# Probability-value products issued as two 64-column halves in a two-layer gated cross-attention and expert kernel

### What does this kernel compute?

```python
# layer 0
logits = jnp.einsum('bshd,bzhd->bhsz', qry, key)
mask = jnp.triu(jnp.ones((S, Z), dtype=logits.dtype)) * MASK_VAL
logits = logits - mask
attn = jax.nn.softmax(logits, axis=-1)
out = jnp.einsum('bhsz,bzhd->bshd', attn, val).reshape(B, S, F)
...
# layer 1
scores = jnp.einsum('bshd,bthd->bhst', qh, kh) * scale
scores = scores + mask[:, None, :, :] * jnp.asarray(-1000000000.0, scores.dtype)
attn = jax.nn.softmax(scores, axis=-1)
out = jnp.einsum('bhst,bthd->bhsd', attn, vh)
```

### What does the change do?

Each product of probabilities and values becomes two: one with the first 64 token columns of the stationary operand, written to partitions 0 to 63, and one with the other 64, written to partitions 64 to 127. The moving operand, the PSUM bank and the semaphores stay as they are.

```diff
+H64 = P // 2
...
                         for k in range(HG):
                             h = (u % 2) * 8 + g * HG + k if L == 0 else g * HG + k
-                            ins = pe.matmul(ps[:, 6, h * (d + 1):(h + 1) * (d + 1)], pt_sb[g][:, k, :],
-                                            vaug[:, h * (d + 1):(h + 1) * (d + 1)], start=True, stop=True)
+                            for t in range(2):
+                                rows = slice(t * H64, (t + 1) * H64)
+                                ins = pe.matmul(ps[rows, 6, h * (d + 1):(h + 1) * (d + 1)], pt_sb[g][:, k, rows],
+                                                vaug[:, h * (d + 1):(h + 1) * (d + 1)], start=True, stop=True)
                     ins.then_inc(A["av_ps", L], 1)
```

### What does the profiler show before the change?

One profiled execution on the slowest core, in us unless ns is written; L12 is line 12 of the kernel. 1 busy time (PEld: TensorE's weight loads), 2 busy tenths in 40 slices (PEclk: granted clock), 3 DMA queues, 4 the chain that ended last, 5 costly groups with the idle time before them and its releaser, 6 DMA issues.

```text
span 1118.8 us, 24415 instructions
## 1 busy us (share of the span) xinstructions
PE 1007.5 (90%) x6840; PEld 891.8 (80%) x6841; DVE 641.7 (57%) x1874; ACT 461.0 (41%) x1088; POOL 310.0 (28%) x523
## 2 busy tenths in 40 slices
PE   4999999999999964999999999958999999929995
PEld 3788888888888854999999999837888888827774
DVE  2667777777777643333323333136899989745552
ACT  1344444444444412444454444413444434306663
POOL 3111212212221131222222223110133323235774
PEclk9999999999999956999999999979999999758998
DMA  6112211123111004110111101021122221032331
GB/s 189 51 51 77 93 59 59 59 70 102 64 59 50 11 24 113 39 33 30 38 34 38 33 29 32 5 78 34 50 68 68 68 65 59 20 91 80 101 104 37
DMA packets 57099, 66.10 MB, mean 59 GB/s; under 512 B 12894, under 2 KB 50903, under 8 KB 57056
## 3 DMA queue, kind: packets, MB, share of 16 engines
q1 hardware_dynamic: 48176, 46.77, 14.3%
q0 software_dynamic: 6816, 16.86, 4.2%
q10 hardware_dynamic: 2064, 1.98, 0.6%
HBM read 45.69 MB, written 21.72 MB: 60 GB/s over the span
## 4 chain that ended last, share of the span: by engine, by line
PE 71%; DVE 14%; issue 7%; POOL 2%; ACT 2%; DMA 1%; DVEq 1%; ACTq 1%; SPq 0%; POOLq 0%
PE ps L947 16%; PE ps L958 15%; PE ps L778 10%; PE ps L755 7%; PE ps L724 5%; PE ps L764 4%; PE ps L736 2%; DVE scratch L1062 2%; PE ps L797 2%; PE ps L739 2%; DVE scratch L1058 2%; DVE scratch L1034 2%; PE ps L822 2%; PE ps L933 1%; PE ps L810 1%
## 5 line engine op out<-in xcount | busy, mean ns | idle before, releaser
L947 PEld LDWEIGHTS ps<-scratch 128*128 128x128 f32 x1560 | 186.4, 195 | 17.3 <-issue 8.2
L947 PE MATMUL ps<-scratch 128*128 128x128 f32 x1560 | 193.3, 280 | 3.9 <-ACT scratch L663 3.0
L778 PEld LDWEIGHTS ps<-scratch 77*128 77x128 f32 x1536 | 189.0, 197 | 6.0 <-DVE scratch L1076 1.6
L778 PE MATMUL ps<-scratch 77*128 77x17 f32 (+1 forms) x1536 | 185.1, 267 | 1.0 <-DVE scratch L1076 0.5
L958 PE MATMUL ps<-w2sb,scratch 128*128 x780 | 185.0, 384 | 0.5 <-ACT scratch L671 0.5
L958 PEld LDWEIGHTS ps<-w2sb,scratch 128*128 128x128 f32 x780 | 142.2, 190 | 22.6 <-issue 1.8
L671 ACT ACTIVATE scratch<-ps,b1T 128x128 f32<-128x128 f32 x390 | 109.4, 379 | 115.7 <-PE ps L958 115.5
L420 POOL TENSOR_TENSOR scratch<-scratch,eps 128x1 f32<-128x1 f32 (+1 forms) x142 | 26.6, 187 | 415.9 <-DVE scratch L1014 143.2
L755 PE MATMUL ps<-scratch 128*128 128x308 f32 x384 | 124.9, 450 | 8.4 <-DVE scratch L1034 6.0
L552 ACT ACTIVATE scratch<-ps 77x512 f32<-77x512 f32 x192 | 103.5, 589 | 48.8 <-PE ps L764 47.7
L1318 DVE TENSOR_SCALAR scratch<-scratch 128x256 f32<-128x256 f32 x78 | 32.3, 414 | 152.2 <-PE ps L933 139.4
(11 more groups left out here) (141 smaller groups left out, 1301.5 us busy)
## 6 DMA issues: line engine op xcount, KB each, us to landing
scratch<-slot_rows SPq DMA_DIRECT2D x78, 129.0 KB, 2.1
w1sb<-in_L_ffn_w_dram SPq DMA_DIRECT2D x16, 512.0 KB, 4.4
w2sb<-in_L_ffn_w_dram SPq DMA_DIRECT2D x16, 512.0 KB, 5.2
xres<-in_x_dram SPq DMA_DIRECT2D x16, 256.0 KB, 5.0
xres<-x_between_layers SPq DMA_DIRECT2D x16, 256.0 KB, 2.7
scratch<-in_ctx_dram SPq DMA_DIRECT2D x32, 77.0 KB
w1sb<-in_L_ffn_W_dram SPq DMA_DIRECT2D x16, 128.0 KB, 2.1
w2sb<-in_L_ffn_W_dram SPq DMA_DIRECT2D x16, 128.0 KB, 2.1
```

Of the source, the lines that this page charges most:

```text
L778: ins = pe.matmul(ps[:, 6, h * (d + 1):(h + 1) * (d + 1)], pt_sb[g][:, k, :], vaug[:, h * (d + 1):(h + 1) * (d + 1)], start=True, stop=True)
L947: ins = pe.matmul(ps[:, 2 * r + n // 4, (n % 4) * P:(n % 4 + 1) * P], w1_tile[:, k, n * P:(n + 1) * P], f_xT[:, k, :], start=(k == 0), sto ...
```

### How fast was the old version?

| | before |
|---|---|
| time, median of 2 runs | 1122.99 us |
| span of the profiled execution | 1118.8 us |
| TensorE matmul busy (PE) | 1007.5 us, 90% |
| TensorE weight load busy (PEld) | 891.8 us, 80% |
| VectorE busy (DVE) | 641.7 us, 57% |
| ScalarE busy (ACT) | 461.0 us, 41% |
| TensorE's part of the chain that ended last | 71% |

### Faster or slower?

Change in run time: -2.6%.

The kernel after the change takes 1092.1 us, the median of two runs (1089.27 and 1094.92), against 1122.99 us. The medians are 30.9 us apart; the ratio is put at 0.9737, 95% interval 0.9706 to 0.9768, so the kernel is 2.6% faster. The lines are shifted: the products are L778 before and L781 after.

What follows compares the result with a forecast made beforehand. TensorE was taken to bound attention. Two half loads were to cost the old 106 ns, adding nothing, and entering and leaving half-wide tiles 15 us on the kernel before, 1122.99 us: 1138 us, range 1070 to 1190.

Steps and rivals of the forecast that it cites:

- What bounds attention: In both attention stages: TensorE, busy 93 to 96%, a product pair every 106 ns, paced by loading 128 token columns.
- The step that failed: Probability-value products: half a load costs about 53 ns, so two halves cost the old 106 ns, no gain, no loss.
- The sum built on it: Whole kernel: no change from the loads plus 15 us for entry and exit of half-wide tiles, giving 1138 us.
- That half a load takes half the time: Weight loads of the products: at 0.86 ns per column, a 64-column load costs about 53 ns.
- the direction forecast: Whole kernel: 1138 us, slower; chances 0.38 slower by over 2%, 0.32 within 2%, 0.30 faster by over 2%.
- Entry and exit: Around each of 96 units: 192 changes to or from half-wide tiles, up to 31 us exposed, half taken, 15 us.
- The rival named for the other side: Products: both halves load at once, 82 us saved, less 30 for changes and 7 for VectorE; 1078 us, chance 30%.
- The third way: Products: halves lose load-matmul overlap, each pair some 80 ns instead of 53; 83 us slower, near 1205 us, chance one in ten.

### Why was the prediction wrong?

**The main cause.** The second half of each product goes to another position of TensorE's array, and weight loads to two positions overlap. With the two halves at their own positions a pair of load and matmul starts every 29 ns on average: two start 6 or 7 ns apart, and the next two 58 ns after them. With the same instructions, but both halves written to partitions 0 to 63 (in all batches but the first), every 59 ns. The first kernel takes 1092.1 us, the second 1142.9 us, where the kernel before takes 1123.0 and 1119.6 us in the same comparisons.

**What bounds attention** was read rightly: TensorE, and within it the pace of loading 128 columns of probabilities for 17 or 33 columns of values, 106 ns a pair over a unit. A unit of the kernel before takes 1.86 us with 17 value columns and 1.87 with 33. The loads were what the change acted on.

**The step that failed** is that two halves cost the old 106 ns, no gain and no loss. At their own positions they cost 2 x 29 = 58 ns. The step took the load records' length by columns (153 ns for 77, 197 ns for 128) as a cost that adds up in a row. The record of a 64-column load is 139 ns long in the kernel after, where one starts every 29 ns: a record's length says nothing of how many run side by side. That half a load takes half the time was right for one position, 58 ns against 112 between most starts. That the two halves come one after the other was an assumption that no trace of the kernel before bore on, given more weight than the case of two loads at once. The sum built on it, 15 us slower at 1138 us, comes near another kernel: with both halves on one position the time was 1142.9 us against 1119.6. The range of 1070 to 1190 us held the measured 1092.1 us, but the direction forecast was the wrong one.

**Entry and exit**, that is the change between products of 128 and of 64 columns at both ends of each unit of 128 tokens by 8 heads, were put at 15 us. Thirty-two pairs at 29 ns are 0.93 us against sixteen at 107 ns, 1.71 us, a gain of 0.78 us a unit; the timeline shows 0.58 net. So 0.20 us a unit is lost, 0.09 of it at entry, and 96 units make 19 us. That term was about right in size. The Trainium skill, TensorEngine Tiling (Array Packing), Key Properties, says that a change of the tiling mode drains TensorE; the 0.20 us a unit agree with that, though they do not show the mechanism.

**The rival named for the other side**, both halves loading at once, was the right mechanism, with a chance of only 30% and a time of 1078 us. Its terms as read from the traces: 75 us from the stream instead of 82 (96 x 0.78), 19 us for entry and exit instead of 30, and 26 us of new waits instead of 7. The last is what was mis-sized most. 75 - 19 - 26 = 30 us, against 30.9 measured. The same page of the Trainium skill says that different tiles can execute weight loads and matmuls in parallel; the 29 against 59 ns agree for loads in two column positions.

**Where the rest of the gain went.** The products also covered work of VectorE. While TensorE ran a unit of them, VectorE built the masked keys of the next batch (1.6 us, two operations); at 1.86 us the products nearly hid that, at 1.11 us they do not, and the scores then wait 0.84 us. Over the run this wait grows from 6.0 to 20.9 us. Another, of the transposes of the routed rows for their norm, grows from 6.5 to 17.2 us. With 51 us of mask additions left out on VectorE, the first was still 16.0 us and whole and halved products were 34.8 us apart instead of 30.9, so the total load of VectorE is at most a small part of the cause. With one of the two key operations left out, the wait fell to 3.0 us and the ratio to the kernel before from 0.9737 to 0.9579, which is 17.7 us. The same cut was not made in the kernel before, where this wait is only 6.0 us. So the first wait is shown by an experiment; that the second grows for the same reason is read from the traces alone.

**The third way**, loads that lose all overlap at 80 ns a pair, did not happen even with both halves on one position (59 ns).

### What carries over to other kernels?

Where the pace of TensorE is that of loading a wide stationary operand for a narrow moving one, it can pay to split the columns of the stationary operand over two positions of the array and to alternate between them: the pace here went from 106 ns per 128 columns to 2 x 29 ns. Alternate finely: with four heads in a row on each position the pace was 39 ns instead of 29, and the kernel's ratio to the kernel before was 0.9817 instead of 0.9737. Before counting on the gain, look at what the shortened work stood in front of: a wait on another engine that it just covered can come back. Here it was the round trip that had to be shortened, not VectorE's load in general.

### What did the runs show of the hardware that was not expected?

- Sixteen pairs of a 64-column load and a matmul on one position take as long as thirty-two on two positions, 1.11 us: leaving the second halves out gave 1093.9 us, ratio 0.9757, against 0.9737 with them.
- In the kernel before, the starts of 128-column loads are mostly 112 ns apart; on one position those of 64-column loads are 58 or 59 ns apart. So the half costs 2 to 3 ns more than half of the whole. Whether each load has a fixed part, of some 5 ns by these two figures, is open.
- Overlap of the two positions does not need them to alternate at each product: with eight pairs in a row on each, the pace was 39 ns, between 29 and 59. In such a unit the first four pairs start 58 to 79 ns apart, and from there on mostly two in every 58 ns, until the last four.
